# Experts of the first two batches on tokens sorted by expert, of the last two on all tokens

**Profile.** One profiled execution on the slowest core, in us unless ns is written; L12 is line 12 of the kernel. 1 busy time (PEld: TensorE's weight loads), 2 busy tenths in 40 slices (PEclk: granted clock), 3 DMA queues, 4 the chain that ended last, 5 costly groups with the idle time before them and its releaser, 6 DMA issues.

```text
span 420.4 us, 5562 instructions
## 1 busy us (share of the span) xinstructions
PE 356.0 (85%) x1896; PEld 235.4 (56%) x1909; DVE 262.3 (62%) x628; ACT 146.0 (35%) x276; POOL 144.6 (34%) x150
## 2 busy tenths in 40 slices
PE   1546678579987999779996899999999899999995
PEld 1333345343464535445454543687788688888883
DVE  6595376882297924971249831576779766666662
ACT  2503404816634265005531146222221323223221
POOL 7331213562012130011003020356354565666563
PEclk9985676979999999999798799999899999999998
DMA  4203650331004210153001200321100242220000
GB/s 109 68 1 81 174 192 1 94 72 38 2 0 115 54 37 0 40 122 93 0 2 50 94 16 2 125 51 50 50 27 25 68 123 69 82 64 26 27 0 25
DMA packets 22216, 23.84 MB, mean 57 GB/s; under 512 B 5117, under 2 KB 17341, under 8 KB 21973
## 3 DMA queue, kind: packets, MB, share of 16 engines
q1 hardware_dynamic: 21805, 23.29, 20.2%
q10 hardware_dynamic: 384, 0.20, 0.2%
HBM read 20.11 MB, written 3.18 MB: 55 GB/s over the span
## 4 chain that ended last, share of the span: by engine, by line
PE 60%; DVE 21%; ACT 5%; issue 4%; DMA 4%; POOL 4%; ACTq 1%; SPq 0%; POOLq 0%; DVEq 0%
DVE nmax_mask L984 6%; PE pC L1337 4%; PE pS L1322 4%; PE pC L1334 4%; PE pS L1319 3%; PE pS L268 3%; PE pS L270 3%; PE pS L269 3%; PE pG L1116 2%; PE pS L1286 2%; PE pA L268 2%; PE pS L1289 2%; PE pB L268 2%; PE pB L270 2%; PE pB L269 2%
## 5 line engine op out<-in xcount | busy, mean ns | idle before, releaser
L586 POOL TENSOR_TENSOR xi_lo<-xi_f,xi_hi 128x512 fp32r<-128x512 f32 x43 | 55.8, 1299 | 53.4 <-ACT xi_hi L739 53.2
L984 DVE TENSOR_REDUCE nmax_mask<-pS 128x3 f32<-128x462 f32 (+1 forms) x96 | 52.7, 578 | 18.1 <-PE pS L1289 17.2
L707 ACT ACTIVATE prob<-pS 128x512 f32<-128x512 f32 x80 | 42.4, 600 | 33.4 <-PE pS L1322 30.3
L739 ACT CAST xi_hi<-xi_f 128x512 fp32r<-128x512 f32 x43 | 26.7, 621 | 65.8 <-DVE xi_f L1039 65.8
L1039 DVE TENSOR_TENSOR xi_f<-sig,pS 128x512 f32<-128x512 f32 x64 | 44.0, 688 | 3.9 <-PE pS L270 0.6
L1286 PE MATMUL pS<-k_stack,q_stack 72*128 72x154 bf16 x256 | 36.7, 249 | 3.2 <-DMA q_stack<-q_scr 3.1
L586 POOL TENSOR_TENSOR act_lo<-xi_f,act_hi 128x512 fp32r<-128x512 f32 x21 | 27.5, 1310 | 27.1 <-ACT act_hi L739 27.1
L1289 PE MATMUL pS<-mbias,ident_bf 128*128 128x462 bf16 (+1 forms) x96 | 36.3, 378 | 0.0
L1286 PEld LDWEIGHTS pS<-k_stack,q_stack 72*128 72x128 bf16 x256 | 22.0, 107 | 12.1 <-issue 7.1
L1283 PE MATMUL pS<-mbiasT,ident_bf 128*128 128x128 bf16 x72 | 17.5, 243 | 11.7 <-DVE nmax_mask L984 11.4
L739 ACT CAST act_hi<-xi_f 128x512 fp32r<-128x512 f32 x21 | 13.0, 620 | 41.0 <-DVE xi_f L1039 41.0
(11 more groups left out here) (332 smaller groups left out, 846.3 us busy)
## 6 DMA issues: line engine op xcount, KB each, us to landing
prob<-w_scr SPq DMA_DIRECT2D x16, 256.0 KB, 3.3
q_stack<-q_scr SPq DMA_DIRECT2D x9, 384.0 KB
q_scr<-q_parts SPq DMA_DIRECT2D x12, 128.0 KB, 2.4
k_stack<-k_scr SPq DMA_DIRECT2D x36, 40.0 KB
res<-in_x_dram SPq DMA_DIRECT2D x4, 256.0 KB, 4.6
prob<-in_L_ffn_wg_dram SPq DMA_DIRECT2D x1, 1024.0 KB, 5.9
prob<-in_L_ffn_wp_dram SPq DMA_DIRECT2D x1, 1024.0 KB, 8.3
ctx_in<-in_L_ffn_wo_dram SPq DMA_DIRECT2D x4, 256.0 KB, 3.1
```

What stands on the lines that cost most here:

```text
L586: pool.tensor_tensor(hid_lo[u % NHID], hid[:, u % 2, :], f32(hid_hi[u % NHID]), ALU.subtract).then_inc(s_hidlo, 1)
L707: act.activation(prob[:, (NSB * b + n) % NBUF, :], score_bank(b, NSA + n)[:, :], ACT.Exp).then_inc(s_exp, 1)
L739: act.copy(hid_hi[u % NHID], hid[:, u % 2, :]).then_inc(s_hidhi, 1)
L984: dve.tensor_reduce(nmax[:, qt, hs[0]:hs[-1] + 1], score_bank(b, n)[:, 0:len(hs) * KEYS].rearrange("p (h k) -> p h k", k=KEYS), AX.X, ALU. ...
```

**Starting point.**

- time, median of 3 runs: 420.85 us (417.34 to 421.03)
- profiled execution: 422.17 us, span 420.4 us
- mean granted TensorE clock: 0.926 of full speed
- busy PE / DVE / ACT / POOL: 356.0 / 262.3 / 146.0 / 144.6 us
- chain that ended last: PE 60%, DVE 21%, ACT 5%, issue 4%, DMA 4%, POOL 4%
- DMA: 23.84 MB, 57 GB/s

**Reference program.**

```python
# _L0_ffn_ref, x is the layer norm of the tokens: B=4, T=512, D=128, E=8, FF=256, K=2
scores = (jnp.einsum('btd,ed->bte', x, router_w) + router_b) / temp
gates = _sinkhorn(scores)               # 3 rounds, over experts and over the tokens of a batch
topk_vals, topk_idx = jax.lax.top_k(gates, K)
topk_gates = topk_vals / (jnp.sum(topk_vals, axis=-1, keepdims=True) + 1e-08)
g = jax.nn.relu(jnp.einsum('btd,edf->btef', x, wg))
p = jnp.einsum('btd,edf->btef', x, wp)
all_out = jnp.einsum('btef,efd->bted', g * p, wo)
gathered = jnp.take_along_axis(all_out, topk_idx[..., None], axis=2)
expert_out = jnp.sum(gathered * topk_gates[..., None], axis=2)
return x + expert_out
```

**Modification.** The batches are routed in three groups, batches 0 and 1 together, then 2, then 3. For batches 0 and 1 the two picks of each of 1024 tokens are ranked by expert (matmuls with a triangle and with ones), each expert's list is padded to whole tiles of 128 rows, and the normed tokens (128 numbers and a row number) are scattered to DRAM by 16 indirect DMAs of 128 rows, over rows that were filled with blanks. They are loaded back as 23 sorted tiles, transposed and split. A tile's expert is read into a register, which gives the address of its weights. Its hidden values are computed with the tokens as the stationary operand, transposed, and multiplied with the f32 weights of the way down; 23 indirect DMAs scatter the results to DRAM by token, two loads per batch bring them back, and DVE adds them with their gates. Batches 2 and 3 keep the dense units (32). The products of the tiles have no gate row; the tokens of batches 0 and 1 are kept in f32 twice for the scatter.

```diff
-    GB = 2
-    GROUPS = NB // GB
+    GRP = [(0, 2), (2, 1), (3, 1)]
+    GB = GRP[0][1]
+    DENSE0 = GB
+    PICKS = 2
+    NT = (PICKS * GB * S + E * (P - 1)) // P
+    CH = 4
+    CHUNKS = [(t0, min(CH, NT - t0)) for t0 in range(0, NT, CH)]
+    NPAIR = (NT + 1) // 2
+    ROW = D + 1
-        UNITS = NB * N
+        UNITS = (NB - DENSE0) * N
+        NSLOT = 3
+        NTHID = 4
+        NY = 4
-        ROUTER_AT = ([34, 35, 35, 36, 37, 38, 39, 40, 41, 42, 42, 43, 44, 45],
-                     [0, 2, 3, 4, 6, 7, 8, 10, 12, 15])
+        ROUTER_AT = ([36, 37, 38, 38, 39, 40, 41, 42, 43, 44, 45, 46],
+                     [0, 1, 2, 3, 4, 5, 7, 9, 11, 13, 25, 25, 26, 30, 26, 34])
+        TAIL_AT = [-1, 0, 0, 1, 2, 2, 2, 4, 6, 6, 6, 12, 8]
+        ROUTER1_AT = [0, 0, 1, 1, 2, 3, 3, 5, 5, 5, 7, 7, 8, 9, 9, 10, 11, 11, 12, 13, 14, 16]
+        ROUTER2_AT = [14, 14, 15, 15, 16, 18, 18, 19, 19, 20, 21, 21, 22]
+        REST2_AT = [1, 1, 2, 3, 3, 4, 5, 6, 8]
+        AHEAD, LOAD_AHEAD = 3, 6
...
+        STEPS += last_group(NB - 1)[:1] + [("load_wo_f", 0, 0)]
+        STEPS += [("load_rows", c, 0) for t0, c in first_up.items() if t0 < LOAD_AHEAD]
+        STEPS += last_group(NB - 1)[1:] + before
+        STEPS += [("sort_T", 0, 0), ("sort_T", 1, 0)]
...
+        for j in range(2 * NPAIR):
+            if j + LOAD_AHEAD in first_up:
+                STEPS.append(("load_rows", first_up[j + LOAD_AHEAD], 0))
+            if j >= 2 and j + AHEAD in first_up and first_up[j + AHEAD] > 1:
+                STEPS.append(("sort_T", first_up[j + AHEAD], 0))
+            if j < NT:
+                STEPS.append(("tile_up", j, 0))
+                STEPS += left_t[j]
+            if j % 2 == 1:
+                k = j // 2 - 1
+                if k >= 1:
+                    STEPS.append(("tile_down", k - 1, 0))
+                if k >= 0:
+                    STEPS.append(("tile_hid_T", k, 0))
+        STEPS += [("tile_down", NPAIR - 2, 0), ("tile_hid_T", NPAIR - 1, 0)] + dense(0)
+        STEPS += [("tile_down", NPAIR - 1, 0)]
+        for u in range(1, UNITS + LAG):
+            STEPS += dense(u)
...
+                elif step == "load_rows":
+                    t0, nt = CHUNKS[b]
+                    sp.wait_ge(s_in, 16 * PICKS * T * GB)
...
+                elif step == "scatter":
+                    if n == 0:
+                        pool.wait_ge(s_filled, 16 * NC)
+                        pool.wait_ge(s_pos, PLACED)
+                        pool.wait_ge(s_extb, (PICKS + 1) * GB)
+                    for t in range(T):
+                        for k in range(PICKS):
+                            blk = t * GB + n
+                            pool.indirect_dma_start(
+                                out=sort_scr[:, :],
+                                out_offset=bass.IndirectOffsetOnAxis(ap=pick_row[k][:, blk:blk + 1], axis=0),
+                                in_=ext[:, k, n * T + t, :], in_offset=None,
+                                bounds_check=NT * P - 1, oob_is_err=False).then_inc(s_in, 16)
...
+                elif step == "tile_down":
+                    pool.wait_ge(s_y, b + 1)
+                    pool.wait_ge(s_meta, CHUNK_OF[pair(b)[-1]] + 1)
+                    if b >= 2:
+                        pool.wait_ge(s_back[b % 2], scattered(b - 2))
+                    for i, j in enumerate(pair(b)):
+                        pool.indirect_dma_start(
+                            out=out_scr[:, :],
+                            out_offset=bass.IndirectOffsetOnAxis(ap=meta[:, j:j + 1].bitcast(I32), axis=0),
+                            in_=expert_y[:, b % NY, i, :], in_offset=None,
+                            bounds_check=PICKS * GB * S - 1, oob_is_err=False).then_inc(s_back[b % 2], 16)
...
+            def tile_up(j, e):
+                c = CHUNK_OF[j]
+                col = (j - CHUNKS[c][0]) * P
+                x_hi, x_lo = (half[:, c % 2, col:col + P] for half in sortT)
+                w_hi, w_lo = (half[:, :, :, :].rearrange("p e w f -> p (e w f)")[:, bass.ds(e * (2 * FF), 2 * FF)]
+                              for half in wgp)
+                three_pass(pe, pTileUp[j % 2][:, :], x_hi, x_lo, w_hi, w_lo).then_inc(s_tileup, 1)
+            def tile_down(j, e):
+                for h in range(HF):
+                    col = (j % 2) * FF + h * P
+                    last = pe.matmul(pTileO[:, (j % 2) * D:(j % 2 + 1) * D], hidT[(j // 2) % 2][:, col:col + P],
+                                     wo_f[:, bass.ds(e * (HF * D) + h * D, D)], start=(j % 2 == 0 and h == 0),
+                                     stop=(h == HF - 1), skip_group_check=True)
+                last.then_inc(s_tiledown, 1)
...
+                elif step == "tile_up":
+                    experts[b] = pe.value_load(tile_expert[0:1, b:b + 1], min_val=0, max_val=E - 1)
+                    pe.wait_ge(s_sortsplit, 2 * CHUNK_OF[b] + 2)
+                    if b >= 2:
+                        pe.wait_ge(s_tilehid, b - 1)
+                    tile_up(b, experts[b])
...
+                elif step == "tile_up":
+                    act.wait_ge(s_tileup, b + 1)
+                    act.activation(relu[:, b % 2, :], pTileUp[b % 2][:, 0:FF], ACT.Relu).then_inc(s_relu, 1)
...
+                elif step == "tile_up":
+                    dve.wait_ge(s_relu, b + 1)
+                    dve.tensor_tensor(tile_hid[b % NTHID], relu[:, b % 2, :], pTileUp[b % 2][:, FF:2 * FF], ALU.mult
+                                      ).then_inc(s_tilehid, 1)
```

More of the change, by code:

```diff
@@ L161, in build_decoder, with normed_of @@
         all_ones = sb("all_ones", [P, P])
-        w_gate = sb("w_gate", [P, T, NB, E])
+        NBLK0 = T * GB
+        mask_bf = sb("mask_bf", [P, NBLK0, E], BF16)
+        by_expert = sb("by_expert", [P, E, NBLK0], BF16)
+        seen_bf = sb("seen_bf", [P, E, NBLK0], BF16)
+        slot_of = sb("slot_of", [P, NBLK0, E])
+        full = {n: sb("full_" + n, [P, E], I32) for n in ("count", "padded")}
+        last_row, first_row = sb("last_row", [P, E]), sb("first_row", [P, E])
+        pick_at = [sb("pick_at%d" % k, [P, NBLK0]) for k in range(PICKS)]
+        pick_sum = sb("pick_sum", [P, NBLK0])
+        pick_row = [sb("pick_row%d" % k, [P, NBLK0], I32) for k in range(PICKS)]
+        pick_w = [sb("pick_w%d" % k, [P, NBLK0]) for k in range(PICKS)]
+        past = sb("past", [1, NT, E])
+        past_n = sb("past_n", [1, NT])
+        tile_expert = sb("tile_expert", [1, NT], I32)
+        ext = late[:, :].rearrange("p (k n c) -> p k n c", k=PICKS, c=ROW)
+        meta = sb("meta", [P, NT])
+        def normed_of(b):
+            return ext[:, 0, b * T:(b + 1) * T, 0:D] if b < DENSE0 else xn_post[:, :, :]
         res = sb("res", [P, NB, T, D])
-        x3 = [sb("x3_hi", [P, NB, S], F32R), sb("x3_lo", [P, NB, S], F32R)]
+        x3 = [sb("x3_hi", [P, 2, S], F32R), sb("x3_lo", [P, 2, S], F32R)]
         q_stack = [sb("q_stack%d" % i, [P, H, S], BF16) for i in range(2)]
@@ L258, in score_bank, with pair, scattered @@
             return pS[((NSA + NSB) * b + k) % len(pS)]
-        def tokens_view(ps):
-            return ps[:, 0:T * GB * E].rearrange("p (t b e) -> p t b e", t=T, b=GB)
+        def pair(k):
+            return list(range(2 * k, min(2 * k + 2, NT)))
+        def scattered(k):
+            return 16 * sum(len(pair(i)) for i in range(k % 2, k + 1, 2))
         def f32(ap):
@@ L283, in build_decoder @@
         N_SMALL = 5
[L284 to L285 removed]
+        EXPERT_STEP = 1
+        EXPERT_STEPS = E // EXPERT_STEP
         EXPERTS_AT = [17, 18, 19, 20, 21, 22, 23, 24]
@@ L386, in build_decoder @@
                 place(mix_in(b + 2) + mix_out(b + 2), FIRST_MIX_AT if b == 0 else MIX_AT)
+            if b == 1:
+                place([("fill_rows", 0, c) for c in range(NC)], FILL_AT)
+                slots[0].append(("sort_consts", 0, 0))
             if b == NB - 2:
@@ L397, in build_decoder @@
             STEPS += [step for slot in slots for step in slot]
[L400 to L403, removed]
+        left_t = [[] for _ in range(NT + 1)]
+        left_u = [[] for _ in range(UNITS + LAG)]
+        r2 = router(2)
+        for steps, at, left in ((post(NB - 1), TAIL_AT, left_t), (router(1), ROUTER1_AT, left_t),
+                                (r2[:len(ROUTER2_AT)], ROUTER2_AT, left_t), (r2[len(ROUTER2_AT):], REST2_AT, left_u),
+                                ([c[1:] for c in COMBINE_AT], [c[0] for c in COMBINE_AT], left_u)):
+            for step, i in zip(steps, at, strict=True):
+                left[i].append(step)
@@ L404, in build_decoder, with dense @@
+        before = left_t.pop()
+        first_up = {t0: c for c, (t0, _) in enumerate(CHUNKS)}
+        STEPS += last_group(NB - 1)[:1] + [("load_wo_f", 0, 0)]
+        STEPS += [("load_rows", c, 0) for t0, c in first_up.items() if t0 < LOAD_AHEAD]
+        STEPS += last_group(NB - 1)[1:] + before
+        STEPS += [("sort_T", 0, 0), ("sort_T", 1, 0)]
+        def dense(u):
+            steps = []
             if u < UNITS:
```

(136 more changed lines are left out.)

514 lines of the change are left out of this document (327 added, 187 removed).

**Outcome.** New time over old: 0.9847, so faster.

The changed kernel took 413.28 us (median of 4 runs, 412.85 to 413.80) against 420.35 us of the kernel before on the same chip: a ratio of 0.9847, 95% interval 0.9804 to 0.9890. That is 7 us less, where 25 us were forecast.

The account below looks back on a forecast made before the run. The prediction took TensorE to bound the kernel from 265 us to the end. It summed 421 - 34 + 10 = 397 us, put at 395 because the last batch's work fills part of the gap, between 381 and 413 us.

Parts of the forecast that it names:

- The matmuls of units and tiles: TensorE from 265 us on: 32 dense units of 2.08 us go, 23 tiles of 1.45 us come, 34 us less.
- the f32 products down: In each tile, two f32 matmuls of 128 columns at 0.22 us each, 0.43 us a tile.
- The gap ahead of the tiles: At 265 us, scatters, reload, transpose and split before the first tile were to cost 4 to 6 us.
- The rows' places: Ahead of the scatters, the routing of the first two batches was expected near 245 us.
- The second router: Between the tiles, two routers instead of one; the second was put at 3 us more.
- Register addressing: In TensorE's queue, register loads and addresses, put at 2 us together with the handover from tiles to units.
- The handover: Where tiles give way to dense units, put at 2 us together with register loads and addresses.
- The strongest way to the other side: GpSimd's sixteen indirect DMAs at 2.5 us each end near 286, kernel at 428 us; slower by over 1%: 0.07.

**Why the prediction was wrong.**

**The outcome and its cause.** The kernel became 7 us faster, 420.35 to 413.28 us, where 25 us were forecast: 32 of 64 dense units, 67 us of TensorE, were replaced by 23 sorted tiles, whose products add up to about half of that, and most of that gain was lost again, chiefly to two things. The routers of the last two batches, now two and most of them set among the tiles, cost 14.5 us (with their steps left out the changed kernel took 398.75 us), where the one of the kernel before cost 5.1 us (with the same steps left out it took 414.07 us against 419.17 us). And the first tile waits for rows that are scattered and loaded back: without the routers, letting the tiles read unsorted tokens from SBUF took the time from 398.75 to 391.30 us, 7.4 us. Both edits set against the kernel before without its router give 414.07 to 391.30 us, a gain of 22.8 us.

The profiled executions show how much this explains. From the attention's last product of queries and keys to the last product up of the last dense unit the change won 12.6 us (150.7 to 138.1 us), 21.4 us less than 34. Of these, 10.2 us are the later start and 6.6 us the routers; the remaining 4.6 us, and 3.7 us that were lost ahead of this stretch, no run isolates.

**The matmuls of units and tiles were priced about right.** The prediction took 32 units at 2.08 us off and put 23 tiles at 1.45 us on, 34 us less. In the pair without routers, with the tiles fed from SBUF, the same stretch fell from 144.5 to 116.9 us, by 27.6 us. The difference to 34 us is mostly the start: the first tile came 9.1 us after the attention's last product of queries and keys, where the first dense unit had come after 3.4 us, because its rows must be transposed and split first. One term was a little low: the f32 products down were put at 0.43 us a tile, a quarter of the time of 512 columns for each product of 128, and took 0.50 us, 1.6 us more for 23 tiles.

**The gap ahead of the tiles was mis-sized: put at 4 to 6 us, it was 10 us.** The first tile started 14.1 us after the attention's last product of queries and keys (264.75 to 278.86 us), the first dense unit of the kernel before after 3.9 us, 10.2 us sooner. The rows' places were ready at 245.0 us, as expected, but in GpSimd's queue a step of the layer norm of batch 2 stood first, so that the first scatter started at 248.54 us. The sixteenth started at 269.15 us: fifteen steps of 1.27 us (0.97 us on GpSimd and 0.30 us to the next), and between the eighth and the ninth a sum for another batch's residual, 1.29 us; two lines of GpSimd's own timeline show it; start, duration, what.

```profile
258.74 1.29 POOL L798 TENSOR_TENSOR res<-x,xn_post 128x512 f32<-128x512 f32 x1
...
269.15 0.97 POOL L729 DMA_INDIRECT sort_scr<-late,pick_row  x1 [0.30 <-issue]
```

The last one landed at 272.3 us, and two reloads of 2.6 and 2.7 us followed one another to 277.7 us. The prediction named the links and didn't add them up: 20.6 us from the first scatter's start to the last one's, 3.2 us for the landing and 5.4 us for the reloads are 29 us, from 248.5 to 277.7 us. The second reload was not needed for the first tile, whose own rows were split at 277.46 us; its transposes only stood ahead in TensorE's queue, which by these times cost about 1.4 us (277.46 to 278.86 us). The Trainium skill, page "DMA: Bandwidth & Descriptors", section "Anatomy of one DMA — SWDGE (gpsimd) path", gives a DMA from GpSimd a fixed part of about 2.0 us however small it is; the trace agrees, the median scatter of 128 rows landed 2.3 us after its issue.

**The second router was mis-sized: put at 3 us more, it was 9.4 us more** (14.5 less 5.1; by the profiled executions 6.6 us, 12.8 less 6.2). The step that failed was to price a router by the idle time alone that the one of before left, 2 us, and to leave the router's own products on TensorE out of the sum. A router of one batch has as many sums over tokens as one of two batches, and with half the columns they take as long: the first line is the one router of the kernel before, the second the two of the changed kernel; count, busy us, mean ns.

```profile
L1396 PE MATMUL pT<-route_gate,all_ones 128*128 128x16 f32 x24 | 2.9, 252 | 0.0
L1741 PE MATMUL pT<-route_gate,all_ones 128*128 128x8 f32 x48 | 5.9, 251 | 1.7 <-DVE route_gate L1407 1.7
```

From the first tile to the last product up TensorE was busy for 115.8 us and idle for 8.3 us in the changed kernel, and busy for 107.4 us and idle for 3.0 us without the two routers: they cost 8.4 us of busy and 5.2 us of idle time. The one router of before cost 3.8 us of busy (143.4 to 139.6 us) and 2.0 us of idle time (3.5 to 1.5 us) from the first dense unit on. So most of the excess is a second router that costs what the first one did. The rest, 2 us here and 4 us by the medians, may come from the shorter stage, which no run tests by itself. The dense stage of before was 147 us long (264.9 to 411.8 us); the tiles' is 52 us, holds most of two routers and the last batch's remainder, and TensorE takes its work in order, so that a router's product that isn't ready stops the tiles behind it. The chain of waits of the change shows such a case; start, duration, what.

```profile
284.54 0.39 ACT decay L931
285.02 0.27 issue
285.29 0.69 DVE x L1303
286.01 0.87 DVE ffn_stats L1196 x4
286.88 0.28 DVE ffn_mv L1199 x4
287.52 0.27 PE pT L1726
287.80 0.64 PE pB L1790 x4
288.50 0.79 PE pS L325
289.29 0.43 PE pS L326
289.72 0.43 PE pS L327
```

The transpose of a maximum (pT, L1726) waits 2.3 us for a step of DVE that stands behind the last batch's residual and its statistics; the tile's transposes (pB) stand behind it in TensorE's queue although their input is long ready, and the products that follow run at 0.43 us again, half the clock. Without the routers the tiles' stage was 9.5 us and the dense stage 4.1 us shorter. Cutting the routers' sums to a quarter, to test the share of their products directly, gave 409.23 us, but the interval of that run overlaps that of the change; so the division into products and waits rests on the busy times of single executions.

**Register addressing was put at 2 us, together with the handover from tiles to units; the addressing cost nothing that can be measured.** With each tile's expert fixed when the kernel is built the time was 412.94 us against 413.28 us. The handover was not tested by itself.

**The attention was not in the sum at all.** In the profiled executions its last product of queries and keys came at 264.75 us after the change and at 261.05 us before it. In variants of the changed kernel whose edits lie behind the attention it came between 260.52 and 265.35 us, so this is a loss of up to 4 us that no run here isolates, and that may be no more than the spread between executions.

**The strongest way to the other side**, a kernel that ends slower at 428 us, asked for 2.5 us for an indirect DMA on GpSimd. The traces show 1.27 us from one to the next, and the 23 scatters of the results held nothing up: TensorE's waits name none of them.

**What to carry to other kernels.**

A side chain on the engine that binds a stage costs its own work as well as the idle time that it leaves there; price both, by leaving the chain out on both sides if need be, before a saving is put down as a gain. Look also at what a finer grouping multiplies: here two routers of one batch each had twice the sums over tokens of one router of two batches, and each sum took as long. Add up a chain of scatter, landing and reload link by link from the moment its first link can start, and look what stands ahead of each link in an in-order queue. Behind a wait of the matmul engine, read the granted clock: here it was 0.50 behind the wait for the rows and behind the wait at 285 us, but 1.00 throughout the 20 us from 310 us in which the kernel before left TensorE idle for 2 us.

**What the hardware showed that was not expected.**

A step of DVE with two inputs in SBUF can take ten times its length while GpSimd does elementwise steps. Timelines of the changed kernel; first DVE, the same operation twice:

```profile
299.74 0.19 DVE L1407 TENSOR_TENSOR route_gate<-route_gate,rcol_lse 128x32 f32<-128x32 f32 x1
...
338.16 1.92 DVE L1407 TENSOR_TENSOR route_gate<-route_gate,rcol_lse 128x32 f32<-128x32 f32 x1
```

GpSimd around the second:

```profile
337.47 1.32 POOL L767 TENSOR_TENSOR xi_lo<-late,xi_hi 128x512 fp32r<-128x512 f32 x1
338.72 1.31 POOL L767 TENSOR_TENSOR act_lo<-late,act_hi 128x512 fp32r<-128x512 f32 x1
```

The step ends at 340.08 us, just behind the end of GpSimd's second operation at 340.03 us. In the run with the experts of the tiles fixed it took 2.86 us beside the same two operations. At 299.74 us GpSimd had just ended an indirect DMA (at 299.53 us) and began the next at 299.84 us, and the step took 0.19 us. The Trainium skill, page "SBUF — State Buffer", section "Who interferes with whom", says that a tensor_tensor with both inputs in SBUF contends with GpSimd's reads; the trace agrees. Part of the 4.1 us that the two routers cost in the stage of the dense units may be this; no run here parts it.
